# P transposed by DMA transfers in place of TensorE, with two banks each for Q and for the product with V

**Profiler page.** How to read it: one execution, slowest core, us unless ns; L and a number is a source line. 1 busy time by engine, 2 the same in 40 slices (tenths; PEclk the granted TensorE clock), 3 DMA queues, 4 the chain that set the end, 5 groups by cost and what they waited for, 6 DMA issues and landing times.

```text
span 2101.7 us, 29400 instructions; the slowest of 8 cores (2092.9 to 2101.7 us)
## 1 busy us (share of the span) xinstructions
PE 1878.8 (89%) x10896; PEld 953.4 (45%) x10896; DVE 872.6 (42%) x1727; ACT 742.9 (35%) x1014; POOL 52.7 (3%) x102
## 2 busy tenths in 40 slices
PE   3889988888888888888888799999999999999999
PEld 2555554444444444444444344444444444444444
DVE  3523326665666666666665733112222122211220
ACT  3644436766667676666675610000000000000000
POOL 0000000000000000000000000000000000000000
PEclk9899999999999999999999999999999999999999
DMA  9656341111121111111211186555555555555530
GB/s 241 209 156 173 87 81 21 31 31 21 21 41 21 31 31 21 31 31 21 40 22 21 21 159 146 109 113 109 113 114 120 123 123 123 122 111 111 111 97 20
DMA packets 30523, 174.95 MB, mean 83 GB/s; under 512 B 3504, under 2 KB 7600, under 8 KB 15792
## 3 DMA queue, kind: packets, MB, share of 16 engines
q0 software_dynamic: 14112, 102.80, 28.3%
q1 hardware_dynamic: 16272, 70.26, 9.4%
HBM read 259.06 MB, written 16.78 MB: 131 GB/s over the span
## 4 chain that ended last, share of the span: by engine, by line
PE 76%; issue 8%; ACT 6%; DVE 6%; DMA 2%; DVEq 0%; ACTq 0%; POOLq 0%; SPq 0%
PE psE L687 21%; PE psE L653 21%; PE psQ L545 14%; PE psV L648 6%; PE psS L616 4%; PE psT L630 4%; PE psV L545 3%; ACT pt L521 3%; PE psKV L583 2%; DVE sb L395 2%; DMA xblk<-x 2%; ACT pb L510 2%; DVE qat L378 1%; DVE pb L406 1%; ACT xnt L494 1%
## 5 line engine op out<-in xcount | busy, mean ns | idle before, releaser
L545 PE MATMUL psQ<-xnt,wqs 128*128 128x512 bf16 x1728 | 436.6, 390 | 88.3 <-DVE qat L378 87.8
L653 PE MATMUL psE<-xnt,wit 128*128 128x512 bf16 x2048 | 449.7, 379 | 1.3 <-DVE wit L421 1.3
L687 PE MATMUL psE<-qat,wot 128*128 128x512 bf16 x2048 | 447.1, 379 | 0.0
L510 ACT ACTIVATE pb<-sb,mx 128x2048 bf16<-128x2048 f32 (+7 forms) x256 | 323.1, 1262 | 113.7 <-DVE mx L395 64.9
L521 ACT COPY pt<-psT 128x1024 bf16<-128x1024 bf16 (+5 forms) x384 | 292.4, 795 | 195.3 <-PE psT L630 195.1
L395 DVE CUSTOM_DVE_ANT_0 sb<-psS,rel_s 128x1024 f32<-128x1024 f32 (+3 forms) x256 | 261.3, 1021 | 148.6 <-PE psS L616 143.9
L687 PEld LDWEIGHTS psE<-qat,wot 128*128 128x128 bf16 x2048 | 200.5, 98 | 241.5
L653 PEld LDWEIGHTS psE<-xnt,wit 128*128 128x128 bf16 x2048 | 199.6, 98 | 239.4 <-issue 1.4
L545 PEld LDWEIGHTS psQ<-xnt,wqs 128*128 128x128 bf16 x1728 | 160.5, 100 | 252.0 <-issue 120.3
L448 DVE SCALAR_TENSOR_TENSOR wit<-wit,sct 128x4096 bf16<-128x4096 bf16 x31 | 137.2, 4425 | 327.4 <-DMA wit<-wqi 327.4
L630 PE MATMUL psT<-ident_s,pb 128*128 128x128 bf16 x2304 | 179.2, 224 | 16.3 <-ACT pt L521 16.0
(11 more groups left out here) (44 smaller groups left out, 640.1 us busy)
## 6 DMA issues: line engine op xcount, KB each, us to landing
xblk<-x SPq DMA_DIRECT2D x16, 2048.0 KB, 9.3
wqs<-wq POOLq DMA_DIRECT2D x32, 1024.0 KB, 9.3
wit<-wqi POOLq DMA_DIRECT2D x32, 1024.0 KB, 11.5
wot<-wo POOLq DMA_DIRECT2D x32, 1024.0 KB, 17.4
xo<-xT SPq DMA_DIRECT2D x32, 512.0 KB, 17.1
out<-xo SPq DMA_DIRECT2D x32, 512.0 KB, 13.6
wkvb<-wkv POOLq DMA_DIRECT2D x1, 2048.0 KB, 31.4
sct<-scales SPq DMA_DIRECT2D x32, 64.0 KB, 16.2
```

The source lines that it names most:

```text
L510: e.activation(p_slice(g, n), s_slice(g, 0, n), AF.Exp, bias=mx[:, g % 4 * 2 + k:g % 4 * 2 + k + 1], scale=-1.0, accum_out=sm[:, g % 4:g % ...
L545: ins = e.matmul(q_bank(i)[:], wqs[:, w0:w0 + 128], xnt[:, dt * 1024 + qc * 512:dt * 1024 + (qc + 1) * 512], start=(dt == 0), stop=(dt == 31))
L653: return e.matmul(e_bank(ob, half), wit[ob % 3][:, dt * 128:(dt + 1) * 128], xnt[:, dt * 1024 + half * 512:dt * 1024 + (half + 1) * 512], ...
L687: ins = e.matmul(e_bank(ob, half), wot[ob % 4][:, h * 128:(h + 1) * 128], qat[:, h * 1024 + half * 512:h * 1024 + (half + 1) * 512], start ...
```

**Old kernel.**

- time, median of 3 runs: 2105.23 us (2103.13 to 2105.4)
- the profiled execution: span of its slowest core: 2101.7 us (cores: 2092.9 to 2101.7)
- TensorE busy: 1878.8 us, 89%
- VectorE busy: 872.6 us, 42%
- ScalarE busy: 742.9 us, 35%
- chain that ended last: PE 76%, issue 8%, ACT 6%, DVE 6%, DMA 2%
- TensorE busy from 1500 to 1600 us (last stage): 100.00 us of 100.00

**Computes.**

```python
xn = _layernorm(x)                                     # x: [4, 2048, 4096]
q = (xn @ Wq).reshape(B, S, 32, 128)
k, v = split(xn @ Wkv)                                 # [B, S, 128] each
scores = einsum('bqhd,bkd->bhqk', q, k) * 128 ** -0.5
scores = where(causal, scores + slopes[:, None, None] * rel, -inf)
probs = softmax(scores)
attn = einsum('bhqk,bkd->bqhd', probs, v)
W = ((w_q - 128.0).reshape(4096, 128, 32) * scales[:, :, None]).reshape(4096, 4096)
return x + attn.reshape(B, S, 4096) @ Wo + xn @ W.T
```

**Modification.** P no longer passes through TensorE, `psT` and ScalarE's copy. Once an item is normalised, SyncE issues one transposing transfer from `pb` to `pt`, with one of four semaphores by the item's number. The first two items of a head wait there for the product with V that last read their part of `pt`. The exponential of item g waits for the transfer of item g - 4, and the products with V wait for their head's transfers. The division comes two items after the exponential instead of one, and the products with V one item later. The Q product and the product with V alternate between two banks each, and ScalarE copies both out instead of VectorE.

```diff
-LAG = 3
+LAG = 4
+NORM = 2
...
+        psV2 = st2.enter_context(nc.psum_tensor("psV2", [128, 512], F32))
+        psQ2 = st2.enter_context(nc.psum_tensor("psQ2", [128, 512], F32))
...
-            return psV if i < NQ1 and i % 2 == 1 else psQ
+            if i < NQ1:
+                return psV if i % 2 == 1 else psQ
+            return psQ2 if i % 2 == 1 else psQ
+
+        def v_bank(i):
+
+            return psV2 if i % 2 else psV
+
+        def pt_blocks(j):
+
+            n = 2 * j + 2
+            if j >= 4:
+                return bass.AP(pt, (j - 4) * 128, [[18 * 512, 128], [512, n], [1, 128]])
+            return bass.AP(pt, 17 * 512 + (3 - j) * 128, [[18 * 512, 128], [-512, n], [1, 128]])
...
+            for g, (h, j) in enumerate(ITEMS):
+                e.wait_ge(pn_ok, g + 1)
+                if g % 8 < 2 and h >= 1:
+                    e.wait_ge(av_ok, 2 * (h - 1) + 1 + g % 8)
+                e.dma_start_transpose(out=pt_blocks(j), in_=p_slice(g, 256 * (j + 1))).then_inc(px_ld[g % 4], 16)
...
-            def q_evict(i):
...
-            def av_evict(i):
...
             for g in range(NSTEP):
-                for i in range(NQ1, len(QG)):
-                    if q_upto(g - 2) < (i - NQ1 + 1) * 32 <= q_upto(g - 1):
-                        q_evict(i)
                 if g < NI:
                     row_min(g, 0)
-                if 1 <= g <= NI:
-                    row_reciprocal(g - 1)
+                if NORM <= g < NI + NORM:
+                    row_reciprocal(g - NORM)
                 if g < NI and len(chunks_of(ITEMS[g][1])) == 2:
                     row_min(g, 1)
-                if 1 <= g <= NI:
-                    normalise(g - 1)
-                if g >= 8 and g % 8 == LAG - 1:
-                    av_evict(2 * (g // 8 - 1))
-                if g >= 8 and g % 8 == LAG:
-                    av_evict(2 * (g // 8 - 1) + 1)
+                if NORM <= g < NI + NORM:
+                    normalise(g - NORM)
...
                 if g >= 4:
-                    e.wait_ge(pt_ok, GR0[g - 3])
+                    e.wait_ge(px_ld[g % 4], 16 * (g // 4))
...
-            def pt_evict(g, k):
...
-            for g in range(NI + LAG):
-                if g >= LAG:
-                    for k in range(len(groups_of(ITEMS[g - LAG][1]))):
-                        pt_evict(g - LAG, k)
+            def av_evict(i):
+                h, lo = i // 2, i % 2
+                q0 = h * 1024 + (0 if lo else 512)
+                e.wait_ge(av_ok, i + 1)
+                e.copy(qat[:, q0:q0 + 512], v_bank(i)[:]).then_inc(ao_ok, 1)
+
+            for g in range(NSTEP):
+                for i in range(NQ1, len(QG)):
+                    if q_upto(g - 2) < (i - NQ1 + 1) * 32 <= q_upto(g - 1):
+                        q_evict(*QG[i])
                 if g < NI:
                     exps(g)
+                if g >= 8 and g % 8 == LAG - 1:
+                    av_evict(2 * (g // 8 - 1))
+                if g >= 8 and g % 8 == LAG:
+                    av_evict(2 * (g // 8 - 1) + 1)
...
-            def p_transposes(g):
...
-                e.wait_ge(pe_ok, GR0[8 * h + 7 + lo])
-                if i >= 1:
-                    e.wait_ge(ao_ok, i)
+                e.wait_ge(px_ld[lo], 32 * (h + 1))
+                e.wait_ge(px_ld[2 + lo], 32 * (h + 1))
+                if i >= 2:
+                    e.wait_ge(ao_ok, i - 1)
...
-                if LAG <= g < NI + LAG:
-                    p_transposes(g - LAG)
```

More of the change, by code:

```diff
@@ L70, in chunks_of @@
     return [(0, n)] if n <= 1024 else [(0, 1024), (1024, n)]
[L73 to L79, removed]
+CH0 = [0]
 for _h, _j in ITEMS:
     CH0.append(CH0[-1] + len(chunks_of(_j)))
-    GR0.append(GR0[-1] + len(groups_of(_j)))
-NCH, NGR = CH0[NI], GR0[NI]
+NCH = CH0[NI]
 Q_BEFORE = {8 + i: [(2 + i, 0)] for i in range(8)}
@@ L215, in build_nc @@
         qa_ok = sem("qa_ok")
-        qv_ok = sem("qv_ok")
         sc_ok = sem("sc_ok")
@@ L221, in build_nc @@
         pn_ok = sem("pn_ok")
-        pt_ok = sem("pt_ok")
-        pe_ok = sem("pe_ok")
+        px_ld = [sem(f"px_ld{i}") for i in range(4)]
         av_ok = sem("av_ok")
@@ L284, in sync_program @@
                     if ob == 1:
-                        e.wait_ge(pt_ok, NGR)
+                        for i in range(4):
+                            e.wait_ge(px_ld[i], 16 * NI // 4)
                     if ob == 2:
@@ L539, in q_matmul @@
                         e.wait_ge(qa_ok, i - 1)
-                    if i >= NQ1:
+                    if NQ1 <= i < NQ1 + 2:
                         e.wait_ge(qa_ok, NQ1)
-                    if i > NQ1:
-                        e.wait_ge(qv_ok, i - NQ1)
+                    if i == NQ1 + 1:
+                        e.wait_ge(xe_ok, 4 * NT)
+                    if i >= NQ1 + 2:
+                        e.wait_ge(qa_ok, i - 1)
                 w0 = h % 2 * D + dt * 128
@@ L603, in scores @@
                 p0 = h * 1024 + pos_of(j) * 128
-                if g % 8 == 0 and h < 10:
+                if g % 8 == 0:
                     e.wait_ge(qa_ok, q_done(h))
-                if g % 8 == 0 and h >= 10:
-                    e.wait_ge(qv_ok, q_done(h) - NQ1)
                 if g == 0:
@@ L618, in scores @@
                     ins.then_inc(sc_ok, 1)
-            def p_transposes(g):
[L621 to L632, removed]
             def by_v(i):
                 h, lo = i // 2, i % 2
-                e.wait_ge(pe_ok, GR0[8 * h + 7 + lo])
-                if i >= 1:
-                    e.wait_ge(ao_ok, i)
+                e.wait_ge(px_ld[lo], 32 * (h + 1))
+                e.wait_ge(px_ld[2 + lo], 32 * (h + 1))
+                if i >= 2:
+                    e.wait_ge(ao_ok, i - 1)
+                if i == 1:
+                    e.wait_ge(xe_ok, 4 * NT)
                 nkb = 8 if lo else 16
@@ L647, in by_v @@
                         rhs, w = pt[:, kb * 512 + o0:(kb + 1) * 512], 512 - o0
-                    ins = e.matmul(psV[:, o0:o0 + w], vt[:, kb * 128:(kb + 1) * 128], rhs,
+                    ins = e.matmul(v_bank(i)[:, o0:o0 + w], vt[:, kb * 128:(kb + 1) * 128], rhs,
                                    start=(kb == 0), stop=(kb == nkb - 1))
@@ L669, in tensor_program @@
                         e.wait_ge(d0_ok, 4)
-                        e.wait_ge(qv_ok, len(QG) - NQ1)
+                        e.wait_ge(qa_ok, len(QG))
                     if m == 32:
```

**Estimate beforehand.** TensorE's order of work was taken to set the pace, though not full. A head falling from 28.6 to 23.5 us saves 5.1 us over about 31 heads, 158 us off 2105, giving 1947 us, range 1875 to 2300.

**After the run.** Faster: a run takes 3.8% less time than it did.

The changed kernel takes 2025.81 us (median of four runs, 2022.03 to 2079.86 us) against 2104.18 us for the kernel before in the same runs: a ratio of 0.9622, 95% interval 0.9605 to 0.964. The profiled execution has a span of 2021.5 us, 80 us less than before.

The account below looks back on a forecast made before the run.

Parts of the forecast that it names:

- the sum: Attention stage: a head falls from 28.6 to 23.5 us; 5.1 us over about 31 heads is 158 us off 2105.
- VectorE and ScalarE had room: Attention heads: VectorE busy 64%, ScalarE 66%; the Q and V evictions could move to ScalarE, leaving 16 to 17 us on VectorE.
- the forecast's way to a slower kernel: Attention transposes at a third of the plain load's rate: 32 us a head plus 3 us queue waits, about 2300 us; slower 0.35.
- about 23.5 us per head: Attention stage: expected time of a head after the change, against 28.6 us before, with queue waits and transfer latency included.
- The price that was in the sum: At a head's start the queue stands still while its first two items wait for products to free their buffer; no separate size.
- the rate of the 2048 KB load: A plain load landing in 9.3 us, taken as the rate for 2.36 MB of transposes per head: 10.7 us.
- 2.8 us a head: Two banks of Q should end most of the 88.3 us in which the Q product waits for its eviction.
- the 5.6 us of the transposes: Per head on TensorE: the change takes off 2304 transposes, 179.2 us in all.

**Why the prediction was half right.**

The forecast was 1947 us (1875 to 2300), faster with a chance of 0.62. The kernel became faster and the time lies in the range, but the gain is 79 us where 158 us were forecast. That the time lies in the range is partly luck: the range was wide, and two errors of the sum partly cancel. The forecast left 2.4 us a head more for waits and latency than a head without loads needs (23.5 against 21.07 us), and it left out 4.7 us a head for the loads.

**What held.** The transposes left TensorE (179.2 us before) and the copies left ScalarE, and the Q product's wait for its eviction went from 88.3 us to 1.3 us. VectorE and ScalarE had room (399.57 and 302.90 us busy of 650). Transposing transfers far slower than a plain load, the forecast's way to a slower kernel, did not come: with no load beside it a transfer lands 2.3 us (2 blocks of 128 columns) to 4.3 us (16 blocks) after its issue, and per time of the engines the transposes move 178 GB/s, the Q weight loads before the change 182 GB/s (16.52 MB in 14.9% of 610 us).

**The step that failed** is the one that left "about 23.5 us per head" after the transposes, the copies and most of the Q product's wait were taken off: it was 25.8 us, against 28.6 us before. Its parts were wrong in three ways, of which the first made the difference.

1. The main cause of the missing gain was left out of the sum. In the attention stage the Q weights of 20 heads are loaded, 1 MB each, one load in 1.35 heads, on the same 16 DMA engines that now transpose. With these loads left out the kernel took 1892.93 us instead of 2025.81 us, 21.07 us a head, better than forecast; so one load costs 133 / 20 = 6.6 us. Most of it is lost while the load runs. The 20 loads were in flight for 206.2 us, in which the engines transposed 9.67 MB. A head that takes 21.07 us needs 2.36 MB, so 9.67 MB are 86.3 us worth of heads, and a load costs an estimated (206.2 - 86.3) / 20 = 6.0 us there. No engine makes this up later, since without any transposes a head still takes 20.42 us. Within the changed kernel, heads with no load in flight, or only in their last 3.4 us, take 21.9 us on average and the others 26.6 us. The Trainium skill (DMA: Bandwidth & Descriptors, Rules for kernel authors) says that transfers from different issuing engines run on the same 16 DMA engines and interleave. The trace agrees: beside a load of GpSimd the transfers of SyncE landed after 7.4 us, ahead of it after 4.3 us.
2. The price that was in the sum, the queue standing still at the start of a head until the products with V free the buffer, did not show. With a second buffer for the first 16 heads the kernel took 2023.1 us, and those heads were no shorter (25.7 against 25.4 us), though that wait was gone from them. ScalarE's most regular wait, that of the fifth item, comes from there (41.9 us in twelve heads without the second buffer, 4.4 us in ten with it), and it is idle time of an engine that does not set the pace: with the loads left out ScalarE still waited 146 of 520 us for transfers, at 21.07 us a head.
3. The transfers were priced at the rate of the 2048 KB load, 10.7 us of all engines per head (10.5 us, since the 2048 KB are 2.10 MB). In the run without loads (440 to 960 us) they moved 57.41 MB in 62.1% of 520 us, 178 GB/s or 13.3 us a head. The Trainium skill (DMA: Bandwidth & Descriptors, Latency and other measured facts) gives 261 GB/s for transposing transfers with a non-contiguous middle dimension. The measured 178 GB/s are less. By itself this price did no harm: 13.3 us fit into a head of 21.07 us.

**What made the gain of 79 us.** Not the transfers alone. With one bank each instead of two, the transfers in place, the kernel took 2101.32 us, the time of before: the Q product then waits for a copy that stands behind exponentials in ScalarE's order (87.5 of 520 us, against 54.2 us before, when VectorE copied). With one bank and no loads it took 2053.85 us. So, with the copies on ScalarE, taking the transposes off TensorE pays only because the second banks let TensorE go on. The forecast had counted the banks as 2.8 us a head beside the 5.6 us of the transposes; left out, they cost 2.4 us with the loads (25.78 to 28.14) and 5.6 us without (21.07 to 26.71). Two other kernels were not tried: one bank each with the copies left on VectorE, and the two banks with the transposes kept on TensorE, where the second banks lie in the place of the transposes' banks.

**What stays open** is how a load holds the transfers up: by the engines' time that it takes from them, or by the lateness of each single transfer. Cutting the load in eight parts spread over eight items took 28 us off (1997.27 us), the same parts at once nothing (2030.86 us), an earlier division on top of the second buffer some 17 us (2006.09 us against 2023.1 us). So lateness explains a part, but none of these runs settles how much: the parts take more of the engines' time than the whole load (8.0 against 6.1 us per MB), and the earlier division brings waits of VectorE. The spread load and the earlier division together were not tried.

At the end of the attention stage the same contention costs once more: the last product with V waited 12.96 us for its transfers beside the first weights of the last stage.

**What to carry to other kernels.**

Work that is moved to the DMA engines has to be added to the transfers that are already there, stretch by stretch: the DMA engines were 15% busy before the change and transposes alone would have fitted, but for the 8 to 18 us of each load both wanted the same engines. Ask of each wait whether its engine sets the pace; the most regular wait of this profile cost nothing measurable, and the 20 loads cost 133 us. A producer with one bank whose reader has other work in its order is only as fast as that order: here the engine was relieved in vain until the bank was doubled as well.

**What the runs showed of the hardware.**

- A transposing transfer moves packets of 256 bytes (2.36 MB in 9482 packets), the weight load mostly packets of 8 KB (1.05 MB in 144). In 9.6 us the load's packets took 62.7% of the engines' time and those of the transposes 41.2%. Cutting the load into rows of 512 columns, issued at once, did not change the time of the kernel (2030.86 against 2025.81 us), and took 8.0 us of all engines per MB instead of 6.1 us.
- TensorE's granted clock in the attention stage was 0.95 before, 0.92 after, 0.99 with the loads left out and 0.89 with one bank and no loads. Three products with V of the kernel after, the same 16 matmuls each (the column before the last two is the clock):

```profile
459.61:462.58 2.97, 2.97 (x17) 1.57 (x18) 2.18 (x7) 2.27 (x3) 0.00 (x0) 1.00 0.15 30
485.54:490.88 5.34, 5.34 (x18) 2.11 (x16) 2.08 (x7) 2.59 (x4) 0.00 (x0) 0.53 0.00 0
818.68:823.09 4.41, 4.41 (x17) 1.89 (x18) 0.00 (x0) 2.43 (x4) 0.00 (x0) 0.67 0.03 5
```

  Ahead of the first stood 0.38 us of scores behind 1.03 us of waiting, and it ran at 2.4 GHz (1.00). Ahead of the second stood 0.58 us of scores behind 6.53 us of waiting, ahead of the third 2.69 us of waiting for a transfer, and both ran for the most part at 1.2 GHz (0.53 and 0.67). So the two longer waits cost more than their own length.
- Twice in the span, at 608.99 and 994.36 us, a transfer took 17.5 and 18.3 us, beside loads of 16.9 and 17.8 us. Core 0 has loads of 17.5 and 16.3 us at 605.3 and 984.9 us. What causes them was not tried.
